# Attention contexts kept with channels in partitions instead of being transposed twice on TensorE

## The diff under test

The contexts are no longer turned on TensorE. SyncE moves each head's 16 rows from the tile of four heads to the partitions of its channels (ctx_rows), and the sums to a tile with heads in partitions (sums). VectorE inverts the sums in four parts, SyncE writes the inverses to DRAM and reads them back, each repeated over 16 partitions (inv_wide), GpSimd multiplies, ScalarE and VectorE split the product for "wo". ctx_t has 2 buffers in place of 6, and the steps of several uses are moved.

```diff
-USES = ((3, "v", 0), (7, "ct", 0), (11, "v", 1), (15, "nm", 1), (19, "proj", 0), (23, "ct", 1), (27, "proj", 1), (31, "ct", 2),
-        (35, "nm", 0), (39, "ct", 3), (43, "proj", 2), (47, "cb", 0), (51, "cb", 1), (55, "wo", 0), (59, "wo", 1), (63, "proj", 3))
+USES = ((3, "v", 0), (11, "v", 1), (15, "nm", 1), (19, "proj", 0), (27, "proj", 1), (35, "proj", 2), (39, "nm", 0),
+        (43, "proj", 3), (51, "wo", 0), (59, "wo", 1))
...
+INVERT_AT = {8: 0, 10: 1, 18: 2, 22: 3}
+CTX_HIGH_AT = 37
+CTX_LOW_AT = {40: 0, 46: 1}
+LN_AT = {54: 0, 62: 1}
+NORM_AT = {5: 0, 7: 1}
+KEPT = 2
+MOVES = 5 * 16
...
+            def move(b, g):
+                sync.wait_ge(ctx_kept, b * GROUPS + g + 1)
+                wait(sync, ct_low, b * 2)
+                for j in range(4):
+                    row = (4 * g + j) * HEAD_DIM % P
+                    sync.dma_start(ctx_rows[row:row + HEAD_DIM, g // 2, :],
+                                   ctx_t[32 * j:32 * j + HEAD_DIM, g % KEPT, :]).then_inc(ctx_moved[g % KEPT], 16)
+                sync.dma_start(sums[4 * g:4 * g + 4, :], ctx_t[HEAD_DIM:P:32, g % KEPT, :]).then_inc(ctx_moved[g % KEPT], 16)
+            def widen(b):
+                sync.wait_ge(inv_done, b * 4 + 4)
+                sync.dma_start(inv_dram, inv[:]).then_inc(inv_saved, 16)
+                sync.wait_ge(inv_saved, b * 16 + 16)
+                for c in range(CH):
+                    sync.dma_start(inv_wide[:, c, :], inv_dram[8 * c:8 * c + 8].rearrange("h (a n) -> h a n", a=1).to_broadcast([8, HEAD_DIM, SEQ])
+                                   ).then_inc(inv_landed, 16)
...
                     sync.dma_start(x_res[:], x_view[s - 1]).then_inc(xres_in, 16)
+                    move(s - 1, GROUPS - 1)
                 if has_m(s):
-                    save(s - 1, 1, 1)
                     wait(sync, exp_full, s * STEPS)
                     load(s + 1, 1 - e, 1)
...
+                if has_w(s):
+                    widen(s - 1)
                 if has_e(s):
                     maxima(s, e, 1)
...
                     save(s, 0, 0)
+                if has_e(s):
+                    move(s, 0)
+                if has_a(s):
                     save(s, 0, 1)
+                if has_e(s):
+                    move(s, 1)
+                if has_a(s):
+                    wait(sync, exp_full, s * STEPS + STEPS // 2)
+                    load(s + 2, e, 0)
                 if has_m(s):
                     maxima(s, 1 - e, 0)
+                if has_e(s):
+                    move(s, 2)
                 if has_a(s):
-                    wait(sync, exp_full, s * STEPS + STEPS // 2)
-                    load(s + 2, e, 0)
                     save(s, 1, 0)
+                    save(s, 1, 1)
...
             def keep_context(b, s, g):
                 act.wait_ge(pv_done, b * 16 + 4 * g + 4)
-                if g == 2 and has_w(s):
-                    act.wait_ge(side_full, used(s, "ct", 3))
-                nc.scalar.activation(ctx_t[:, (b * GROUPS + g) % KEPT, :], ps_pv[:], ACT.Copy).then_inc(ctx_kept, 1)
+                wait(act, ctx_moved[g % KEPT], (b * GROUPS + g) // KEPT * MOVES)
+                nc.scalar.activation(ctx_t[:, g % KEPT, :], ps_pv[:], ACT.Copy).then_inc(ctx_kept, 1)
...
+            def context_high(s):
+                act.wait_ge(ctx_scaled, s)
+                if s > 1:
+                    act.wait_ge(side_full, used(s - 1, "wo", 1))
+                nc.scalar.activation(ct_hi[:], ctx_rows[:], ACT.Copy).then_inc(ct_high, 1)
...
+            def invert(i, s):
+                if i == 0:
+                    for r in range(KEPT):
+                        dve.wait_ge(ctx_moved[r], s * GROUPS // KEPT * MOVES)
+                    wait(dve, inv_saved, (s - 1) * 16)
+                q = slice(i * P, (i + 1) * P)
+                nc.vector.reciprocal(inv[:, q], sums[:, q]).then_inc(inv_done, 1)
+            def context_low(i, s):
+                dve.wait_ge(ct_high, s)
+                nc.vector.tensor_tensor(ct_lo[:, i], ctx_rows[:, i], ct_hi[:, i].bitcast(F32), ALU.subtract).then_inc(ct_low, 1)
...
+                pool.wait_ge(inv_landed, w * 32 + 32)
+                nc.gpsimd.tensor_tensor(ctx_rows[:], ctx_rows[:], inv_wide[:], ALU.mult).then_inc(ctx_scaled, 1)
```

More of the change, by code:

```diff
@@ L39 @@
 STEPS = 64
-USES = ((3, "v", 0), (7, "ct", 0), (11, "v", 1), (15, "nm", 1), (19, "proj", 0), (23, "ct", 1), (27, "proj", 1), (31, "ct", 2),
-        (35, "nm", 0), (39, "ct", 3), (43, "proj", 2), (47, "cb", 0), (51, "cb", 1), (55, "wo", 0), (59, "wo", 1), (63, "proj", 3))
+USES = ((3, "v", 0), (11, "v", 1), (15, "nm", 1), (19, "proj", 0), (27, "proj", 1), (35, "proj", 2), (39, "nm", 0),
+        (43, "proj", 3), (51, "wo", 0), (59, "wo", 1))
 LATE = ("proj", "wo")
[L46 to L50, removed]
+SPLIT_AT = {11: 0, 14: 1}
+INVERT_AT = {8: 0, 10: 1, 18: 2, 22: 3}
[5 more added lines that the diff above has]
+MOVES = 5 * 16
 PRESENT = {"proj": (-2, 13), "v": (-1, 14), ("nm", 0): (-1, 14), ("nm", 1): (0, 15),
-           "ct": (1, 16), "cb": (1, 16), "wo": (1, 16)}
+           "wo": (1, 16)}
 FIRST, LAST = -2, BATCH
@@ L98, in wait, with attention @@
         eng.wait_ge(semaphore, count(x))
-def attention(nc, io, y1, q_parts_dram, k_parts_dram, rows_dram):
+def attention(nc, io, y1, q_parts_dram, k_parts_dram, rows_dram, inv_dram):
     with ExitStack() as ctx:
@@ L129, in attention @@
         ctx_t = sb("ctx_t", [P, KEPT, SEQ])
-        inv = sb("inv", [P, TILES, HEADS])
-        ctx_tok = sb("ctx_tok", [P, TILES, DIM])
+        ctx_rows = sb("ctx_rows", [P, CH, SEQ])
+        sums = sb("sums", [HEADS, SEQ])
+        inv = sb("inv", [HEADS, SEQ])
+        inv_wide = sb("inv_wide", [P, CH, SEQ])
         ct_hi = sb("ct_hi", [P, CH, SEQ], F32R)
@@ L168, in attention @@
         nm_high = sem("nm_high")
-        w_part = sem("w_part")
+        ct_low = sem("ct_low")
+        ctx_moved = [sem(f"ctx_moved{i}") for i in range(KEPT)]
+        inv_done = sem("inv_done")
+        inv_saved = sem("inv_saved")
+        inv_landed = sem("inv_landed")
+        ctx_scaled = sem("ctx_scaled")
         saved = [[sem(f"{n}{f}_saved") for f in range(CH)] for n in "qk"]
@@ L193, in attention @@
         w_raw = [probs[:, i, :].rearrange("p (c n) -> p c n", c=CH) for i in range(4)]
-        bv_cols = ctx_tok[:, 0, :].rearrange("p (c m) -> p c m", c=CH)
+        bv_cols = inv_wide[:, 0, 0:DIM].rearrange("p (c m) -> p c m", c=CH)
         block = ctx.enter_context(nc.Block())
@@ L295, in slot @@
                     save(s, 0, 0)
+                if has_e(s):
+                    move(s, 0)
+                if has_a(s):
                     save(s, 0, 1)
-                if has_m(s):
-                    maxima(s, 1 - e, 0)
+                if has_e(s):
+                    move(s, 1)
                 if has_a(s):
@@ L302, in slot @@
                     load(s + 2, e, 0)
+                if has_m(s):
+                    maxima(s, 1 - e, 0)
+                if has_e(s):
+                    move(s, 2)
+                if has_a(s):
                     save(s, 1, 0)
+                    save(s, 1, 1)
             slots(sync, slot)
@@ L372, in fill @@
                             (xt_hi[:, c, t], xt_lo[:, c, t], w_hi[:, 2, c], w_lo[:, 2, c]) for c in range(CH)])
[L373 to L381, removed]
                 if kind == "wo":
+                    pe.wait_ge(ct_low, s * 2)
                     for h in range(2):
@@ L465, in read @@
                                          ps_side[:].rearrange("p (t h d) -> p t h d", t=2, h=HEADS), ACT.Copy).then_inc(side_read, 1)
-                if kind == "cb":
-                    nc.scalar.activation(ct_hi[:, i], ps_side[:], ACT.Copy).then_inc(ct_high, 1)
                 if kind == "nm":
@@ L483, in slot @@
                     for kind, i in uses_at(s, u):
-                        if kind in ("proj", "v", "nm", "cb"):
+                        if kind in ("proj", "v", "nm"):
                             read(kind, i, s, e)
+                    if u == CTX_HIGH_AT and has_w(s):
+                        context_high(s)
                     if u in SPLIT_AT and has_a(s):
@@ L524, in read @@
                                                    in1=parts[k][:, 0, f, :].bitcast(F32), op0=ALU.add, op1=ALU.subtract).then_inc(side_read, 1)
[L525 to L537, removed]
                 if kind == "wo":
@@ L584, in slot @@
                         row_max(s + 1, u // 2)
-                    for kind, i in uses_at(s, u - 1) if u else uses_at(s - 1, STEPS - 1):
+                    for kind, i in uses_at(s, u - 1):
                         if kind in LATE:
-                            read(kind, i, s if u else s - 1, e if u else 1 - e)
+                            read(kind, i, s, e)
                     for kind, i in uses_at(s, u):
@@ L590, in slot @@
                             read(kind, i, s, e)
+                    if u in INVERT_AT and has_w(s):
+                        invert(INVERT_AT[u], s)
```

(5 more changed lines are left out.)

## The computation

```python
q, k, v = (split_heads(x @ W + b) for W, b in ((Wq, bq), (Wk, bk), (Wv, bv)))
scores = einsum('bhqd,bhkd->bhqk', q, k) / sqrt(16) + slopes * rel
ctx = einsum('bhqk,bhkd->bhqd', softmax(scores), v)        # heads joined again
x = layernorm(x + ctx @ Wo + bo)
h = gelu(x @ W1[7] + b1[7])
x = layernorm(x + (h @ W2[7] + b2[7]) * softmax(x @ Wr.T)[:, 7:8])
```

## Baseline

| what | value |
|---|---|
| time, median of three | 1498.55 us |
| the profiled execution: its time / its span | 1505.39 us / 1503.6 us |
| TensorE matmul, busy | 1377.8 us (92%) |
| VectorE, busy | 1079.3 us (72%) |
| ScalarE, busy | 835.5 us (56%) |
| GpSimd, busy | 166.1 us (11%) |
| granted TensorE clock, mean of the core | 0.949 |
| row maxima on VectorE, L516 | 512 x 1219 ns |
| exponentials on ScalarE, L435 | 1024 x 595 ns |

### Its profile

How to read it: one execution, slowest core, us unless ns; L and a number is a source line. 1 busy time by engine, 2 the same in 40 slices (tenths; PEclk the granted TensorE clock), 3 DMA queues, 4 the chain that set the end, 5 groups by cost and what they waited for, 6 DMA issues and landing times. The chain is left out here.

```text
span 1503.6 us, 23475 instructions
## 1 busy us (share of the span) xinstructions
PE 1377.8 (92%) x8455; PEld 821.0 (55%) x8455; DVE 1079.3 (72%) x1685; ACT 835.5 (56%) x1490; POOL 166.1 (11%) x151
## 2 busy tenths in 40 slices
PE   3688999999999999999999999988399999999997
PEld 1343443444444444434444444423389999999997
DVE  3678888888888888888888888822356565656565
ACT  1137767767767777676677676755143333433341
POOL 0000000000000000000000000000032222222222
PEclk9569999999999999999999999967599999999999
DMA  6564466555645745666466447000402121212120
GB/s 139 118 113 114 99 115 115 124 109 114 130 91 127 139 101 128 112 113 131 103 116 126 96 114 139 4 30 29 143 17 85 42 84 42 84 42 84 42 84 29
DMA packets 101860, 141.54 MB, mean 94 GB/s; under 512 B 11352, under 2 KB 55912, under 8 KB 101736
## 3 DMA queue, kind: packets, MB, share of 16 engines
q1 hardware_dynamic: 101776, 140.44, 42.5%
HBM read 89.01 MB, written 50.46 MB: 93 GB/s over the span
## 5 line engine op out<-in xcount | busy, mean ns | idle before, releaser
L516 DVE TENSOR_REDUCE mx<-ps_max 128x2 f32<-128x1024 f32 x512 | 617.0, 1219 | 131.6 <-PE ps_max L353 129.7
L435 ACT ACTIVATE probs<-ps_exp 128x512 f32<-128x512 f32 x1024 | 563.4, 595 | 214.0 <-PE ps_exp L330 213.4
L330 PE MATMUL ps_exp<-qs,ks 52*128 52x512 f32 x1024 | 400.5, 468 | 22.0 <-ACT probs L435 21.8
L353 PE MATMUL ps_max<-ks,qs 50*128 50x512 f32 x1024 | 374.4, 466 | 20.4 <-DVE mx L516 11.7
L330 PEld LDWEIGHTS ps_exp<-qs,ks 52*128 52x128 f32 x1024 | 163.4, 188 | 331.5 <-ACT probs L435 294.1
L340 PE MATMUL ps_pv<-probs,vals 128*32 128x512 f32 x2048 | 280.6, 621 | 0.9 <-ACT probs L435 0.9
L871 ACT ACTIVATE act_out<-ps,b 128x512 f32<-128x512 f32 x128 | 88.1, 688 | 182.9 <-PE ps L813 182.0
L353 PEld LDWEIGHTS ps_max<-ks,qs 50*128 50x128 f32 x1024 | 149.4, 192 | 34.1 <-DVE mx L516 21.2
L831 PE MATMUL ps<-w_hi,h_hi 128*128 128x256 f32 x512 | 148.1, 289 | 1.2 <-issue 1.1
L831 PE MATMUL ps<-w_lo,h_hi 128*128 128x256 f32 x512 | 144.3, 282 | 0.0
L831 PE MATMUL ps<-w_hi,h_lo 128*128 128x256 f32 x512 | 144.1, 281 | 0.0
(11 more groups left out here) (98 smaller groups left out, 1749.4 us busy)
## 6 DMA issues: line engine op xcount, KB each, us to landing
qs<-q_parts_dram SPq DMA_DIRECT2D x192, 128.0 KB, 4.2
ks<-k_parts_dram SPq DMA_DIRECT2D x192, 128.0 KB, 6.9
q_parts_dram<-q_parts SPq DMA_DIRECT2D x64, 256.0 KB, 6.6
k_parts_dram<-k_parts SPq DMA_DIRECT2D x64, 256.0 KB, 2.0
rows_to_turn<-attn_out SPq DMA_DIRECT2D x18, 512.0 KB, 4.7
xt<-in_inputs_turned SPq DMA_DIRECT2D x16, 512.0 KB, 4.1
x_res<-in_L_attn_inputs SPq DMA_DIRECT2D x16, 512.0 KB, 3.9
attn_out<-normed SPq DMA_DIRECT2D x16, 512.0 KB, 6.0
```

Of the source, the lines that this page charges most:

```text
L330: nc.tensor.matmul(ps_exp[u % 2][:], ks[e][low:low + ROWS_EXP, c, kt * P:(kt + 1) * P], qs[e][low:low + ROWS_EXP, c, :], start=True, stop= ...
L353: last = nc.tensor.matmul(ps_max[n % 2][:, odd, :], qs[e][low:low + ROWS_MAX, c, qt * P:(qt + 1) * P], ks[e][low:low + ROWS_MAX, c, :], st ...
L435: nc.scalar.activation(probs[:, u % 8, :], ps_exp[u % 2][:], ACT.Exp).then_inc(exp_done, 1)
L516: nc.vector.tensor_reduce(mx[:, c // 4, qt, :].rearrange("p (o c) -> p o c", o=2)[:, :, c % 4:c % 4 + 1], ps_max[n % 2][:], AX_X, ALU.max) ...
```

## Measured

The edit cost 13.5% of the run time.

The changed kernel took 1703.67 us (median of four, 1699.09 to 1705.21) beside 1499.49 us for the kernel before: a ratio of 1.135, 95% interval 1.131 to 1.139. The profiled execution has a span of 1697.3 us, 193.7 us more than before.

What follows compares the result with a forecast made beforehand. TensorE was taken to bound the attention slots at 59.2 us, SyncE's queue to take the gain back: 58.7 us plus 1 us, about 59.8 us a slot, 0.6 more; 15 slots are 9 us. Predicted 1508 us, between 1445 and 1560.

Steps and rivals of the forecast that it cites:

- this chain: SyncE's queue from slot head to landed maxima: a slot takes about 59.8 us, 0.6 more than before; slower, chance 0.55.
- Six blocks of transposes are 4.4 us of each slot: TensorE in the attention slots: removing six blocks at 0.6 to 0.9 us each would leave a slot of 55 us.
- 41.5 us from the head of the slot to the first move: Wait for the last ct_low: 46/64 of 55 us is 39.5, plus some 2 us for row maximum and split.
- 14.2 us for the queue to issue what stands between the first move and the last of the maxima: SyncE's queue: ten small transfers 5.4 us, a save 0.84, twelve loads 5.5, four transfers of maxima 2.46.
- 3 us until the maxima have landed: End of the queue's run: some 3 us until the last has landed, below the 6.9 us of a crowded queue's load.
- 1 us for the middle: First half's inversion at step 8 and second half's maxima behind the inverses' round trip: 1 us allowed for both together.
- the third copy of contexts would wait inside the same interval: ScalarE at step 50: its third copy of contexts waits for the first move too, inside the same interval.

## Review

### Why the prediction was wrong

The main cause of the 204 us is the place of two waits in the program of the one queue that issues all transfers. The move of the first contexts waits until the previous sequence's contexts have been read out of a tile with one buffer (the last ct_low, behind step 46 of 64), and the loads and maxima without which the next slot cannot begin stand behind it; the maxima of the second half stand behind the round trip of the inverses. With two buffers for the moved contexts and their sums, and those maxima ahead of the inverses, and the same transfers and arithmetic otherwise, the kernel took 1497.08 us in place of 1703.67. The buffers alone gave back 151.4 us, the order of the maxima alone 55.3. Of the buffers' part 96.6 us also came back with one buffer when the loads and maxima were put ahead of the first two moves, so that much is the wait at the head of the slot. The rest goes with ScalarE's third copy of contexts, which waited 2.95 us a slot for the held-back move there and not at all with two buffers; no run took that wait away by itself.

The prediction named this chain, and its direction (slower) was right. It gave it 0.6 us a slot and 9 us in all; a slot lost 13.1 us. What failed is the size of the chain's terms, the first one above all. Its steps:

- *Six blocks of transposes are 4.4 us of each slot, since TensorE bounds it.* This failed. TensorE was busy 56.55 of 59.0 us in a slot before, but with 18 of these 24 transposes left out of the kernel before, some 2.0 us of its work in each slot, the time was 1498.06 us beside 1498.89, and in the trace the slot was shorter by 0.6 us. With both waits mended and all 24 gone, the slot took 58.0 us in the mean, not 55: TensorE then waited for the exponentials, 63.3 us in all in place of 21.8. Time freed on the engine was in part time spent waiting for the next exponential. The Trainium skill, "Perfetto Trace Analysis", section "Identifying the Most-Contended Engine", warns that the busy share of matmuls is a poor measure of how near TensorE is to its limit; this case agrees, at 96% busy and with a time that did not fall with the work.
- *41.5 us from the head of the slot to the first move.* This failed by most: it was 50.6 us (mean of four slots, 583.73 to 632.27 the shortest with 48.5). Some 3 us of the difference are a base that was too short, because the transposes did not shorten the slot as assumed: with both waits mended the same stretch took 44.5 us (612.06 to 656.61 us of that trace; other slots up to 3.6 us more). The rest is the wait in the middle of the slot and the clock. The wait, for maxima behind the round trip of the inverses, was 2.8 to 4.6 us; the prediction added 1 us for it, and taking it away was worth 3.7 us a slot. The clock the sum did not have at all: around the head TensorE was granted 1.2 GHz for 6.5 us or more, at least 3.5 of them with products running, and with products that nobody uses run in the two waits the kernel took 1677.99 us, at least 1.7 us a slot less.
- *14.2 us for the queue to issue what stands between the first move and the last of the maxima.* It was 15.5 us (632.27 to 647.52, 15.2 us, and three more like it). This term was sound.
- *3 us until the maxima have landed.* It was 6.7 us (647.52 to 654.66 the longest with 7.1). Twelve loads of 128 KB, issued just ahead, and the saves behind them kept the DMA engines full (share 1.1 in that stretch); the estimate should have been the 6.9 us of such a load, which the profile had, and which was put aside.

50.6, 15.5 and 6.7 are 72.8 us, and the same four slots took 72.7. The prediction's three terms were 58.7 (59.7 with its 1 us for the middle, written as about 59.8), so the first is short by 9.1, the last by 3.7 and the queue by 1.3 us.

The thought that the third copy of contexts would wait inside the same interval held as far as the changed kernel goes: it waited 3 us a slot and TensorE lost its clock behind it, but the head of the next slot came later still. Once the order of the queue was mended, with one buffer, that wait was there still, and the kernel took 1607.03 us and not the 1552.29 us of the kernel with two buffers.

That a wait stands in the issuing queue, and not with the transfer, is what the Trainium skill says in "DMA: Bandwidth & Descriptors", section "Anatomy of one DMA — SWDGE (gpsimd) path": the DMA engines never wait on semaphores, the issuing sequencer does before it dispatches. The section is on transfers that GpSimd issues; here SyncE issues them, and its trace agrees: between 615.92 and 632.27 the queue issued nothing, the save of the keys behind the waiting move went out at 635.40, though VectorE had finished them at 613.77, and the loads behind that from 639.45 on.

What stays open is what exactly sets the 59.2 us of the slot before, and why the time as a whole, with both waits mended, was no shorter than before although a slot in that trace was 1.2 us shorter. The trace shows waits for ScalarE and VectorE of 0.2 to 0.5 us between the steps, and no run took one of them away.

### What to carry to other kernels

Before a new wait goes into a queue that issues for several consumers, list what stands behind it and when that is needed; a tile with one buffer that is read late in a period makes the whole queue late. Here a second buffer gave back 151.4 us, and a place further down the queue 96.6. Add up the chain from the event that ends the wait to the last landing with the landing times of a full queue, and count the clock that TensorE loses in a wait of some microseconds as part of the wait's price. And price work on a busy engine by leaving it out once: at a share of 96%, some 2.0 us less of work in a slot made the slot 0.6 us shorter and the whole time no shorter.

### What the runs showed of the hardware

- A transfer's issuing took its time by the piece and not by bytes: four moves of 32 KB took 2.41 to 2.46 us in the slot shown and one of sums, 8 KB, 0.54 us, while a load of 512 KB took 0.44 us. Twenty small transfers are 12 us of a queue in each slot.
- The clock fell behind waits of different length: TensorE idled 2.90 us before step 32 at 616.42 and kept 2.4 GHz, idled 3.66 us at the same step of the next slot and fell to 1.2 GHz, and in the first of these slots fell behind an idle time of 2.18 us at 637.78. The Trainium skill, "TensorE: Matmul & The Clock Gate", section "HAM oscillation — how this bites in real kernels", tells of a kernel that waits for a transfer in each round of its loop and loses the clock each time; here TensorE fell to 1.2 GHz at six of the seven heads of slots between 513 and 950 us, and at the seventh it had waited only 1.03 us.
- VectorE's reciprocal went by the columns, not by the elements: 0.93 us for 16x128, 0.25 us for 128x16 out of PSUM and 0.18 us for 128x4.
